# Latent attention: the high parts of the non-rope queries are copied out of PSUM by ScalarE instead of VectorE

**Profile.** The page is one execution under the profiler, slowest core; times in us unless marked ns, Lnnn a source line. Parts: engine busy times, 40 slices in busy tenths (PEclk is TensorE's granted clock), DMA queues, the critical chain, the costliest instruction groups (busy, mean ns, idle before and its releaser), DMA issues.

```text
span 4547.7 us, 45570 instructions
## 1 busy us (share of the span) xinstructions
PE 3830.8 (84%) x16352; PEld 2483.2 (55%) x16352; DVE 2576.8 (57%) x4355; ACT 1675.3 (37%) x2871; POOL 1356.0 (30%) x1074
## 2 busy tenths in 40 slices
PE   6869778887978874898999887999878888879999
PEld 4647534435844432555555546788644444457887
DVE  5645356664456652768677755433356666654333
ACT  2433246653235540232323233222245555532222
POOL 3234312214320102333323314444221211143442
PEclk8979889998989996999999998999989999989999
DMA  1010000001000002100010111000000000010000
GB/s 56 1 38 5 29 1 1 1 1 42 1 22 5 5 10 78 26 19 25 18 26 17 26 31 41 21 29 5 16 1 1 1 1 1 1 58 21 26 12 19
DMA packets 32765, 83.35 MB, mean 18 GB/s; under 512 B 6304, under 2 KB 7456, under 8 KB 32288
## 3 DMA queue, kind: packets, MB, share of 16 engines
q1 hardware_dynamic: 32544, 80.44, 5.7%
HBM read 59.44 MB, written 4.19 MB: 14 GB/s over the span
## 4 chain that ended last, share of the span: by engine, by line
PE 53%; DVE 23%; ACT 5%; POOL 3%; issue 2%; DMA 1%; SPq 0%; DVEq 0%; POOLq 0%; ACTq 0%
PE ps L226 11%; PE ps L228 10%; PE ps L227 10%; DVE max_cols L1149 7%; PE ps L1096 4%; DVE max_cols L2142 3%; PE ps L1090 2%; PE ps L296 2%; PE ps L1081 2%; DVE q_lo L2126 2%; ACT probs L1126 1%; PE ps L1086 1%; PE ps L800 1%; PE ps L1940 1%; PE ps L1077 1%
## 5 line engine op out<-in xcount | busy, mean ns | idle before, releaser
L1149 DVE TENSOR_REDUCE max_cols<-ps 128x1 fp32r<-128x512 f32 x1024 | 635.9, 680 | 285.6 <-PE ps L1081 284.9
L1126 ACT ACTIVATE probs<-ps 128x512 f32<-128x512 f32 x1024 | 546.4, 603 | 247.0 <-PE ps L1090 157.0
L754 POOL TENSOR_TENSOR h_lo<-h,h_hi 128x512 fp32r<-128x512 f32 x304 | 392.5, 1291 | 815.3 <-ACT h_hi L834 815.3
L911 DVE TENSOR_TENSOR gated<-silu,ps 128x512 f32<-128x512 f32 x288 | 198.0, 688 | 687.2 <-PE ps L228 657.4
L828 ACT ACTIVATE silu<-ps 128x512 f32<-128x512 f32 x304 | 181.9, 598 | 926.8 <-PE ps L228 926.7
L226 PE MATMUL ps<-xn_hi,w_hi 128*128 128x512 f32 x1216 | 479.4, 394 | 0.0
L227 PE MATMUL ps<-xn_lo,w_hi 128*128 128x512 f32 x1216 | 476.0, 391 | 0.0
L228 PE MATMUL ps<-xn_hi,w_lo 128*128 128x512 f32 x1216 | 475.6, 391 | 0.0
L330 POOL CAST o_hi<-o_scaled 128x512 fp32r<-128x512 f32 x64 | 39.1, 612 | 897.2 <-DVE o_scaled L1171 897.2
L1096 PE MATMUL ps<-probs,v_aug 128*32 128x512 f32 x2048 | 302.1, 665 | 0.0
L226 PEld LDWEIGHTS ps<-xn_hi,w_hi 128*128 128x128 f32 x1216 | 230.7, 190 | 49.4 <-issue 1.0
(11 more groups left out here) (463 smaller groups left out, 7899.0 us busy)
## 6 DMA issues: line engine op xcount, KB each, us to landing
raw<-in_w_ffn SPq DMA_DIRECT2D x76, 448.0 KB, 3.3
raw<-raw SPq DMA_DIRECT2D x256, 64.0 KB, 2.0
composed_inputs<-in_m_latent SPq DMA_DIRECT2D x1, 5120.0 KB, 15.6
raw<-in_w_mamba SPq DMA_DIRECT2D x8, 448.0 KB, 6.0
raw<-in_w_latent SPq DMA_DIRECT2D x5, 448.0 KB, 16.9
x<-in_x SPq DMA_DIRECT2D x4, 512.0 KB, 6.5
gated_pattern<-gated SPq DMA_DIRECT2D x4, 512.0 KB, 3.1
raw<-gated_pattern SPq DMA_DIRECT2D x4, 512.0 KB, 4.2
```

The source lines that it names most:

```text
L754: nc.gpsimd.tensor_tensor(HL[:, b % 3, :], hb[:, b % 2, :], HH[:, b % 3, :].bitcast(F32), ALU.subtract).then_inc(G.sem, G.step((s, ev)))
L911: nc.vector.tensor_tensor(ga if routed(i) else hb[:, i % 2, :], sg[:, i % 2, :], bank[2 + i % 2], ALU.mult).then_inc(V.sem, V.step((s, "ga ...
L1126: nc.scalar.activation(self.PB[:, n % 8, :], self.scores(n), ACT.Exp, scale=self.scale).then_inc(A.sem, A.step((s, ("exp", n))))
L1149: nc.vector.tensor_reduce(self.MB[:, self.tile_of(g, h) % 2, q, col:col + 1], self.psum(ev), op=ALU.max, axis=AX.X, negate=True).then_inc( ...
```

**Timings so far.**

- median of 3 executions: 4559.63 us
- lowest and highest: 4549.64 and 4569.51 us
- the profiled execution's own time: 4549.46 us
- its span in the profile: 4547.7 us
- PE busy: 3830.8 us (84%)
- VectorE (DVE) busy: 2576.8 us (57%)
- ScalarE (ACT) busy: 1675.3 us (37%)
- GpSimd (POOL) busy: 1356.0 us (30%)

**Computes.**

```python
b, s, _ = hidden_states.shape
q_mid = rmsnorm(hidden_states @ q_a_w.T, q_a_ln_w)
q = (q_mid @ q_b_w.T).reshape(b, s, H, D_Q).transpose(0, 2, 1, 3)      # H = 16, D_Q = 192
q_nope, q_pe = (q[..., :D_NOPE], q[..., D_NOPE:])                      # 128 and 64
kv_a = hidden_states @ kv_a_w.T
kv_lora, k_pe_flat = (kv_a[..., :KVR], kv_a[..., KVR:])                # KVR = 64
k_pe = k_pe_flat.reshape(b, s, H, D_ROPE).transpose(0, 2, 1, 3)
kv = rmsnorm(kv_lora, kv_a_ln_w) @ kv_b_w.T
...
q_pe = apply_rope(q_pe, cos, sin)
k_pe = apply_rope(k_pe, cos, sin)
qf = jnp.concatenate([q_nope, q_pe], -1)
kf = jnp.concatenate([k_nope, k_pe], -1)
scale = D_Q ** (-0.5)
scores = jnp.einsum('bhqd,bhkd->bhqk', qf, kf) * scale
probs = jax.nn.softmax(scores.astype(jnp.float32), axis=-1).astype(dt)
ctx = jnp.einsum('bhqk,bhkd->bhqd', probs, v)
main_out = ctx.transpose(0, 2, 1, 3).reshape(b, s, H * D_V) @ o_w.T
```

**Change tried.** In each group two copies (64 rows for each of the two heads) move from VectorE to ScalarE. ScalarE does them at their place in the list of events, after PE's `qn`; VectorE waits for them and then subtracts as before. The release of the PSUM bank is still VectorE's.

```diff
@@ -1989,6 +1989,11 @@
                             act.wait_ge(swapped, 64 * n)
                         act.wait_ge(PE.sem, PE.at((s, ev)))
                         nc.scalar.activation(rope_in, bank[slot(ev)], ACT.Copy).then_inc(A.sem, A.step((s, ev)))
+                    elif kind == "qn":
+                        act.wait_ge(PE.sem, PE.at((s, ev)))
+                        for i in (0, 1):
+                            r = slice(64 * i, 64 * i + 64)
+                            nc.scalar.activation(QH[r, ev[1] % 2, i, :], bank[slot(ev)][r, :], ACT.Copy).then_inc(A.sem, A.step((s, ev)))
                     elif kind == "bias":
                         act.wait_ge(PE.sem, PE.at((s, ev)))
                         nc.scalar.activation(MR_[:, ev[1] % 2, :], bank[slot(ev)], ACT.Copy).then_inc(A.sem, A.step((s, ev)))
@@ -2127,11 +2132,7 @@
                                                     ALU.subtract).then_inc(V.sem, V.step((s, ev)))
                     elif kind == "qn":
                         g = ev[1]
-                        dve.wait_ge(PE.sem, PE.at((s, ev)))
-                        for i in (0, 1):
-                            r = slice(64 * i, 64 * i + 64)
-                            nc.vector.tensor_copy(QH[r, g % 2, i, :], bank[slot(ev)][r, :]).then_inc(V.sem, V.step())
-                        after_last()
+                        dve.wait_ge(A.sem, A.at((s, ev)))
                         for i in (0, 1):
                             r = slice(64 * i, 64 * i + 64)
                             nc.vector.tensor_tensor(QL[r, g % 2, i, :], bank[slot(ev)][r, :], QH[r, g % 2, i, :].bitcast(F32),
```

**Outcome.** About level: a run takes 0.38% less time than it did.

| | before | after |
|---|---|---|
| median of 21 executions each | 4559.18 us | 4541.41 us |
| lowest and highest | 4548.07 and 4569.51 us | 4527.24 and 4557.14 us |
| ratio (95% interval) | | 0.9962 (0.9951 to 0.9973) |
| span of the profiled execution | 4547.7 us | 4543.9 us |

A forecast was written before the change was run, and what follows sets the result against it. PE was taken to set the pace of the latent stage. Waits before the subtraction (17 us) plus the maxima (6) less waits for ScalarE (2) gave about 20 us less, 0.45%: 4540 us, range 4521 to 4560.

The forecast's parts named there:

- 17 and 6 less 2: Latent stage: 17 us before VectorE's subtraction, 6 us at the row maxima, less 2 us waiting for ScalarE; about 20 us.
- The pace is PE's, and a shorter VectorE pays only where PE waits for it: Latent stage: PE busy 781.5 of 865 us, VectorE 638.9; a shorter VectorE can gain about 84 us at most.
- 2 us against the gain: Groups where VectorE comes early: it waits for ScalarE's two copies, some 0.2 us each, about 2 us lost.
- 17.2 us of PE's idle time end on this subtraction and come back: PE's idle time ending on VectorE's subtraction: 12.7 us before output projections, 4.5 us before row-maximum matmuls, all counted as gain.
- A tenth to a fifth of the 45.1 us that PE waits for VectorE's row maxima comes back too, 4 to 9 us: Later in each group: of PE's 45.1 us idle time ending on the maxima, 4 to 9 us also given back.
- The other side, ScalarE's copies ahead of an exponential: ScalarE's order: PE waits 0.6 us per group for a delayed exponential, 19 us net loss, 4578 us; no separate chance given.

**Why the prediction came out right, and which terms of its sum were wrong.**

The kernel became 17.8 us faster, from 4559.18 to 4541.41 us. The prediction was 4540 us, 20 us less (its terms, 17 and 6 less 2, add up to 21). The direction and the engine that paid were right; that the number came so close is luck, as the terms below show.

**The main cause.** In one group of each sequence, the fifth, TensorE (PE) stood still 2.6 to 2.9 us for VectorE's subtraction of the queries' low parts, and in all four cases the matmuls behind ran at a granted clock of 0.50, the 1.2 GHz level. Taking the two copies off VectorE shortened the wait to 1.2 to 1.4 us, and the clock stayed at 1.00, the 2.4 GHz level. That is 11.8 of the 18.6 us by which the latent stage is shorter in the traces of before and after, one execution each. Over the whole stage half of the 18.6 us is less waiting (9.3 us), and half is the same matmuls in less time (9.3 us), at a mean granted clock of 0.98 in place of 0.96. With the change made in those four of 32 groups alone, the four stretches lost 12.0 us and the kernel took 4550.0 us where before is 4557.2; with the change everywhere else it took 4556.1 us.

**The pace is PE's, and a shorter VectorE pays only where PE waits for it: held.** VectorE lost 43.0 us of work and the time 17.8 us. The 38.2 us that ScalarE took on cost nothing visible. The prediction put 2 us against the gain for VectorE waiting on ScalarE's copies, 0.2 us in each such group. VectorE waited 18.4 us for them, in ten groups and up to 3.3 us in one, but none of PE's five remaining waits for the subtraction lies behind one of these.

**17.2 us of PE's idle time end on this subtraction and come back: the step that was mis-sized.** Of the 12.7 us before the output projections 7.6 came back (5.1 were left), and of the 4.5 before the row-maximum matmuls 2.2. The prediction counted each wait as if it could vanish, from one group in which it was 0.68 us. But 10.7 of the 12.7 us were four waits of 2.6 to 2.9 us, and two copies of 0.69 us can take only about 1.4 us from each. The number and the longest of the waits before show it: 8 waits, 12.7 us, the longest 2.9.

**A tenth to a fifth of the 45.1 us that PE waits for VectorE's row maxima comes back too, 4 to 9 us: wrong.** They were 46.8 us after, for the same 248 matmuls.

**The term that was missing: the clock.** Behind each long wait about eight matmuls began 0.43 us apart instead of 0.23. With the wait at 2.60 us in both, the same stretch took 28.61 us without the slow matmuls and 30.18 us with them, so they cost 1.57 us. Four times 1.57 us is 6.3 us. The whole stage adds up so: 7.6 and 2.2 us of waiting, 6.2 us of clock in the four fifth groups (11.8 less the 5.6 us of waiting there), and 2.6 us spread over the other groups, 18.6 us. About 1.5 of those 2.6 us are the clock too, as a balance: of the stage's 32 groups, fewer matmuls were slow in the second, sixth, eighth and fourteenth, and seven were slow in the tenth, where none had been before. The sum came out right by errors of opposite sign. The waiting was put 7 us too high and the maxima 6 us; against them stand 6 us of clock and 2.6 us in other groups that the sum left out, and 2 us for ScalarE that were not paid.

TensorE's clock has only two levels by the Trainium skill's page "TensorE: Matmul & The Clock Gate", section "What's actually happening": 4 or 8 of every 8 pulses pass. The trace agrees: 0.50 and 1.00 in the granted clock. The length of a wait alone did not decide whether it fell. Of the twelve waits of 2.00 to 2.86 us in front of the fifth groups' output projections, in the kernel before, in the one with all but the fifth groups changed and in the one with one head of two changed there, ten brought it down. One of 2.00 us and one of 2.60 us left it alone; one of 2.05 us and another of 2.60 us brought it down. In the same place none of the twelve waits of 0.4 to 1.4 us did, in the changed kernel, in the one with only the fifth groups changed and in the one before with the addition later. But elsewhere in the stage of before it fell around waits of 1.13 and 0.69 us in one group and not around 1.12 and 0.69 us in another, so what else decides stays open.

**Why the fifth group.** GpSimd adds the pattern branch to the stream there, once per sequence, and VectorE's copy of the rotated queries took 2.59 us beside it instead of 0.42 us. With that addition placed later the copy was fast, PE's wait at the same place 0.4 to 0.9 us, no matmul behind it slow, and the kernel before took 4546.4 us against 4557.2, without the change. The change was therefore worth most because it shortened a delay that another engine had caused. The Trainium skill's page "SBUF — State Buffer", section "SBUF: two separate sides", says that VectorE and GpSimd share a pair of ports as an exclusive lock, held for a whole instruction. The trace fits a stop rather than a slowing: the copy, 0.42 us alone, began 0.07 us behind the 2.38 us addition and ended 0.3 us after it.

**The other side, ScalarE's copies ahead of an exponential: did not happen.** The prediction's way to a slower kernel was that PE waits 0.6 us per group for an exponential held up by these copies. PE has no new wait for an exponential, and from one group to the next no stretch grew by over 0.2 us but one, by 1.57 us, which is the tenth group's clock. It grew by 1.47 us in the kernel before with only the addition moved.

**What to carry to other kernels.**

Split a sum of waits by its longest member before you count it as gain: what an edit takes off an engine ahead of a wait bounds what the wait can lose. A wait behind which TensorE's clock falls costs more than its length (here 1.57 us on top of 2.6), so shorten the longest waits first, even if they are few. And ask why a wait is long: here moving one 2.4 us GpSimd addition per sequence gave 11 us (4557.2 to 4546.4), and with the change on top the kernel took 4531.8 us.

**What the runs showed of the hardware.**

- A VectorE copy of 64x512 from SBUF took 0.42 us alone and 2.59 us when a GpSimd addition of 128x1024 had begun 0.07 us before it. Its 64 copies of the same size out of PSUM never took more than 0.70 us, also the 13 that ran beside a GpSimd instruction.
- The larger collision of this kind is still there. VectorE's subtraction of 64x512 for the rotated queries took 0.68 to 0.69 us in the 13 cases without a GpSimd instruction beside it, and 1.01 to 1.79 us in the 51 with one (kernel before).
- The price of the clock after a wait has steps: in the same place of two sequences, in one program, 2.00 us of waiting left the matmuls at 0.40 us and 2.05 us brought seven of them to 0.63. Behind equal waits of 3.06 us, in another place, it was low from the first matmul in one sequence and only later in another, and the stretch took 30.72 and 30.13 us.
- ScalarE's copy of 64x512 out of PSUM took 0.593 us and its copy of 128x512 0.597 us, VectorE's of 64x512 0.686 us: the rows made no difference on ScalarE.
